# Expert stage of a two-layer block: the C product moved to GpSimd, chunks of two states, pair sums

## The chip, the cores and the metric

One core of a Trainium2 chip runs the whole program. The metric is the device time of one execution in microseconds (us). The engines are named as in the profile: PE (TensorE, with PEld for its weight loads), DVE (VectorE), ACT (ScalarE), POOL (GpSimd) and SP (SyncE, which issues the DMAs here).

## What is computed

Two layers in sequence on x of 4 x 512 tokens x 512 features. Each layer adds a gated state-space block (its input is a context sequence, its gate the normalized x) and then a gated feed-forward block. The first feed-forward block is a mixture of experts (8 experts, the two chosen by summed router scores, applied to all tokens); the second is a gated unit whose hidden part goes through a Hadamard transform. Cut to what matters here:

```
# state-space block, per batch b, channel e (512) and state n (16)
state = state * exp(delta[b,e,t] * A[e,n]) + (delta*u)[b,e,t] * B[b,n,t]
y[b,e,t] = sum_n state[n] * C[b,n,t] + D[e] * u[b,e,t]
# experts, on n(x) = layernorm(x), for the two chosen experts k
h = gelu(n(x) @ w1[k] + b1[k]);  out += rw[k] * (h @ w2[k] + b2[k])
```

## The kernel before

The program has four stages, each ended by a barrier over all engines: the state-space block of layer 0 (with the preparation of layer 1's), the expert stage, a short norm and gate stage, and the feed-forward block of layer 1. The change lies in the expert stage; in it PE computes layer 0's experts while DVE, ACT and PE also run the scans of layer 1's state-space block, whose result does not depend on the experts.

The expert stage is unrolled into 16 windows w: two halves of the tokens (1024 each), two experts each, four column groups of 512 hidden columns each. A window has eight up steps (12 matmuls of 128x512 each: operands are split into a high and a low fp16 part, three products), a gelu per up step on ACT (`gelu`), which writes the fp32 hidden block `h32` (two buffers) and its fp16 high part, a remainder per up step on DVE (`lo_hidden`), eight down steps on PE, each evacuated by DVE into x (`evac`), and two weight blocks whose high part ACT makes (`split_hi`) and whose remainder DVE makes (`lo_weights`). Up steps use PSUM banks 0 to 3, down steps 4 to 6, the state sums bank 7.

Beside it each window does one unit u of the scan: one batch and 128 channels, 16 states, 512 time steps. It is cut into four chunks of four states, 2048 elements per partition. Per chunk: four exponentials on ACT into `dA` (`exps`), the product with B on DVE into `st` (`b_times`), the scan on DVE in place (`scan`), the product with C on DVE in place (`times_c`), and 16 turns on PE that add the chunk into bank 7 (`sum_chunk`, behind a D step at the unit's first chunk). `copy_y` on ACT empties bank 7 and SP stores it. `dA` and `st` have two slots each. GpSimd makes only delta * u per unit.

The order on each engine is written out by hand in the loops; engines meet at counting semaphores, and an engine runs its own list strictly in order. SP loads in order too: per window the unit's inputs (`unit_load`), the second weight block, a store of y, the next first weight block; at each expert also biases and the B and C broadcasts (`bc_load`). DVE adds b2 to eight tiles in one go where an expert begins (line 1545). The order of DVE in a window is: B product, scan, C product of each chunk, with remainders, weights and evacuations between them.

In the first stage the same scan for layer 0 is already built in the other way: chunks of two states (1024 elements), the B product on PE into PSUM, the scan on DVE (line 1343) and the C product on GpSimd (line 1686).

Of the kernel before, what the change touches and what calls it, by code (L numbers as in the profile page):

```python
# [23 lines left out]
ND, NH = 3, 4  # L24
KC = DC // P
# [54 lines left out]
def build(nc, d):  # L80
# [10 lines left out]
    dA = sb("dA", [P, 2, CH, L])  # L91
    st = sb("st", [P, 2, CH, L])
# [80 lines left out]
    b2b = h32[:, 0]  # L173
# [45 lines left out]
    dA_ready = two("dA_ready")  # L219
    dA_free = two("dA_free")  # L220
    bx_ready = two("bx_ready")
    p_ready = two("p_ready")
    st_free = two("st_free")
# [43 lines left out]
    use_bank = {}  # L267
    HAD_STEPS = (1, 6, 10, 13, 22, 25, 28, 31)
# [4 lines left out]
    def _(sp):  # L273
# [203 lines left out]
        for hf in range(2):  # L477
# [4 lines left out]
            for i in range(2):  # L482
# [67 lines left out]
    def _(pe):  # L550
# [208 lines left out]
        def sum_chunk(m):  # L759

            u, c = m // NC, m % NC
            s2 = u % 2
            if c == 0:
                if u:
                    pe.wait_ge(y_out_ready, u)
                pe.wait_ge(pt_in1[s2], 16 * (u // 2) + 16)
                if u == 0:
                    pe.wait_ge(diag_ready, 1)
                for t in range(TT):
                    mm(bank[7][:, t * P:t * P + P], pt[:, s2, 0, t * P:t * P + P], diagD[:, u % ET, :],  # L770
                       start=(t == 0), stop=True, skip_group_check=True)
            pe.wait_ge(p_ready[c % 2], m // 2 + 1 + CR_TWO)
            for n in range(CH):
                for t in range(TT):
                    last = mm(bank[7][:, t * P:t * P + P], st[:, c % 2, n, t * P:t * P + P], ident[:, :],  # L775
                              is_transpose=True, start=False, stop=True, skip_group_check=True)
            last.then_inc(st_free[c % 2], 1)

        for hf in range(2):
            pe.wait_ge(xT_in, 32 * hf + 32)  # L780
            for i in range(2):
                for k in range(NG):
                    w = 4 * (2 * hf + i) + k
                    pe.wait_ge(w1_lo, w + 1 + CR_ONE)
                    for g in range(2):
                        for f in range(FT):

                            pe.wait_ge(h_full, 8 * w + 4 * g + f - 4 + 1 + CR_HID)
                            for kd in range(KD):
# [3 lines left out]
                            if g == 0 and f == 1 and w:  # L793
                                sum_chunk(4 * w - 1)
                            if g == 1 and f == 2:
                                sum_chunk(4 * w)
                    pe.wait_ge(w2_lo, w + 1 + CR_ONE)
                    for g in range(2):
                        pe.wait_ge(hid_lo, 8 * w + 4 * g + FT + CR_TWO)
                        for t in range(TT):  # L800
# [3 lines left out]
                            for f in range(FT):  # L804
                                last = mm3(bank[4 + n % 3][:, :], [hT[:, a, g, f, t * P:t * P + P] for a in range(2)],
                                           [w2g[:, a, f, :] for a in range(2)], f == 0, f == FT - 1)
                            last.then_inc(down_done, 1)
                            if n == 1:
                                sum_chunk(4 * w + 1)
                            if n == 6:  # L810
                                sum_chunk(4 * w + 2)
        sum_chunk(NC * NB * ET - 1)
# [60 lines left out]
    def _(act):  # L873
# [264 lines left out]
        def exp4(slot, delta, l, et, c):  # L1138

            for n in range(CH):  # L1140
                last = A(dA[:, slot, n, 1:], delta, ACT.Exp, scale=negA[l][:, et, CH * c + n:CH * c + n + 1])  # L1141
            return last

# [6 lines left out]
        def exps(b, et, c):  # L1150
            s, m = c % 2, 8 * b + 2 * et + c // 2
            if c == 0:
                act.wait_ge(pt_in1[et % 2], 16 * (2 * b + et // 2) + 16)
            act.wait_ge(dA_free[s], m + CR_ONE)
            exp4(s, pt[:, et % 2, 1, 1:], 1, et, c).then_inc(dA_ready[s], 1)

        def gelu(w, k, g, f):
# [4 lines left out]
            A(h32[:, f % 2], bank[f][:, :], ACT.Gelu_apprx_tanh, bias=b1s[:, k * FT + f:k * FT + f + 1], scale=1 / (S_X * S_W)).then_inc(h_full, 1)  # L1162
# [12 lines left out]
        def copy_y(u):  # L1175

            act.wait_ge(st_free[1], 2 * u + 2 + CR_ST)
            if u:
                act.wait_ge(y1_out, 16 * u)
            A(y1s, bank[7][:, :], ACT.Copy).then_inc(y_out_ready, 1)  # L1180

        split_hi(w1_in, 16, w1g[:, 0], stage, up_done, CR_UP, w1_hi)
        for j in range(NB):
            for k in range(NG):
                w = 4 * j + k
                exps(j, k, 0)
                exps(j, k, 1)
                split_hi(w2_in, 16 * w + 16, w2g[:, 0], stage, down_done, 8 * w + CR_DOWN, w2_hi)
                if k == 0:

                    act.wait_ge(b1_in, 16 * j + 16)
                    act.wait_ge(b2_used, j + 1 + CR_ONE)
# [6 lines left out]
                exps(j, k, 2)  # L1199
# [62 lines left out]
    def _(dve):  # L1262
# [239 lines left out]
        def b_times(b, et, c):  # L1502
            s, m = c % 2, 8 * b + 2 * et + c // 2
            if c == 0:
                dve.wait_ge(q1_ready, ET * b + et + 1)
# [284 lines left out]
```

## Time and profile before

| | |
|---|---|
| three runs | 2134.91, 2134.64, 2130.68 us (median 2134.64) |
| profiled execution | 2130.89 us, its span 2129.1 us |
| PE busy | 1910.1 us (90%) |
| DVE busy | 1551.5 us (73%) |
| ACT busy | 1054.3 us (50%) |
| POOL busy | 504.0 us (24%) |

The expert stage begins with the first up step at 712 us and ends where the next stage's first DVE instruction starts, at 1568 us. Busy time is read by stage, since the four stages have different limits. Instructions of one engine overlap in the records by some hundredths of a us, so costs are read from start to start of neighbours.

### The profile page before, as it was taken

The numbers are of one execution on the slowest core, as the hardware profiler recorded it, in microseconds if no ns is written. First come the engines' busy times: TensorE is split into PE (matmuls) and PEld (weight loads), VectorE is DVE, ScalarE is ACT, GpSimd is POOL, SyncE is SP. The second block draws the span as 40 slices with busy tenths as digits, with TensorE's granted clock in tenths as the row PEclk, the third lists the DMA queues.
The fourth block names the chain that finished last, engine by engine and source line by source line (L and its number), as shares of the span: only waits on it lengthen the run. The fifth ranks groups of instructions, "written<-read, shape, count | busy, mean of one in ns | idle before, by whom it ended". The sixth has DMA issues, their size and how long they took to land.

```text
span 2129.1 us, 26428 instructions
## 1 busy us (share of the span) xinstructions
PE 1910.1 (90%) x10514; PEld 1147.9 (54%) x10514; DVE 1551.5 (73%) x1321; ACT 1054.3 (50%) x1428; POOL 504.0 (24%) x222
## 2 busy tenths in 40 slices
PE   3998997998887699989998999999946999999999
PEld 1777776777686355545554555455523444444444
DVE  3777866866865799999999999999975545433333
ACT  3786686685774355545554555455523223312222
POOL 1689578468583000010000000100000000000000
PEclk8999998999997799999999999999967999999999
DMA  4113214214112811151125111511122111121111
GB/s 162 63 48 133 86 43 159 93 36 151 61 36 65 330 55 55 56 217 55 55 97 215 55 55 50 222 55 55 45 84 79 60 42 38 59 99 60 60 59 39
DMA packets 92574, 185.69 MB, mean 87 GB/s; under 512 B 10994, under 2 KB 27634, under 8 KB 88370
## 3 DMA queue, kind: packets, MB, share of 16 engines
q1 hardware_dynamic: 92466, 184.20, 24.8%
q8 instruction: 74, 1.21, 0.2%
q14 instruction: 34, 0.28, 0.0%
HBM read 152.32 MB, written 31.85 MB: 87 GB/s over the span
## 4 chain that ended last, share of the span: by engine, by line
PE 39%; DVE 39%; issue 7%; ACT 7%; POOL 5%; DMA 2%; SPq 1%; DVEq 0%; ACTq 0%; POOLq 0%
PE ps L755 25%; DVE st L1494 12%; DVE st L1509 6%; DVE st L1500 6%; PE ps L650 5%; DVE st L1343 3%; POOL st L1686 3%; DVE pool L1528 2%; PE ps L670 2%; DVE x_sb L1536 2%; DVE pool L1515 2%; PE ps L576 1%; ACT pool L1173 1%; POOL bc L1677 1%; ACT dA L1023 1%
## 5 line engine op out<-in xcount | busy, mean ns | idle before, releaser
L755 PE MATMUL ps<-pool 128*128 128x512 f16 x3840 | 849.5, 380 | 47.5 <-DVE x_sb L1536 21.9
L755 PEld LDWEIGHTS ps<-pool 128*128 128x128 f16 x3840 | 374.6, 98 | 495.0 <-DVE x_sb L1536 31.1
L1686 POOL TENSOR_TENSOR st<-st,bc 128x1024 f32<-128x1024 f32 x128 | 315.9, 2472 | 173.2 <-DVE st L1343 172.8
L1343 DVE TENSOR_TENSOR_SCAN st<-dA,ps 128x1024 f32<-128x1024 f32 x128 | 291.5, 2280 | 83.5 <-PE ps L670 72.8
L650 PEld LDWEIGHTS ps<-bc,x_sb 128*128 128x128 f32 x2048 | 260.2, 203 | 65.8 <-issue 48.0
L1494 DVE TENSOR_TENSOR_SCAN st<-dA,st 128x2048 f32<-128x2048 f32 x64 | 283.5, 4430 | 1.7
L650 PE MATMUL ps<-bc,x_sb 128*128 128x128 f32 x2048 | 271.8, 289 | 10.3 <-DVE st L1343 9.1
L1141 ACT ACTIVATE dA<-pt,negA 128x511 f32<-128x511 f32 x256 | 161.8, 709 | 194.0 <-DVE st L1494 182.1
L1737 POOL TENSOR_TENSOR pt<-pt 128x512 f32<-128x512 f32 x16 | 49.0, 3065 | 766.4 <-DMA pt<-prep 766.4
L1023 ACT ACTIVATE dA<-x_sb,negA 128x511 f32<-128x511 f32 x256 | 170.0, 713 | 82.6 <-DVE st L1343 82.2
L1162 ACT ACTIVATE pool<-ps,b1s 128x512 f32<-128x512 f32 x128 | 87.7, 686 | 190.1 <-DVE pool L1528 176.8
L1641 DVE SCALAR_TENSOR_TENSOR pool<-ps,bc 128x512 f32<-128x512 f32 x64 | 44.2, 691 | 186.4 <-ACT bc L1244 186.4
L755 PE MATMUL ps<-bc,pool 128*128 128x512 f16 x768 | 176.2, 379 | 1.8 <-DVEq L255 1.8
L755 PE MATMUL ps<-bc 128*128 128x512 f16 x768 | 176.2, 379 | 0.0
L1244 ACT ACTIVATE bc<-ps 128x512 f32<-128x512 f32 x64 | 38.2, 597 | 275.4 <-PE ps L755 275.3
L1500 DVE TENSOR_TENSOR st<-st,bc 128x2048 f32<-128x2048 f32 x64 | 146.7, 2292 | 0.0
L1509 DVE TENSOR_TENSOR st<-pt,bc 128x2048 f32<-128x2048 f32 x64 | 146.0, 2282 | 0.2
L775 PE MATMUL ps<-ident,st 128*128 128x128 f32 x1024 | 125.0, 276 | 17.4 <-DVE st L1500 17.3
L670 PE MATMUL ps<-ident,st 128*128 128x128 f32 x1024 | 134.5, 275 | 0.0
L775 PEld LDWEIGHTS ps<-ident,st 128*128 128x128 f32 x1024 | 115.4, 142 | 32.5 <-DVE st L1500 26.9
L755 PEld LDWEIGHTS ps<-bc 128*128 128x128 f16 x768 | 75.2, 98 | 90.6
L755 PEld LDWEIGHTS ps<-bc,pool 128*128 128x128 f16 x768 | 75.1, 98 | 89.9 <-issue 2.2
(143 smaller groups left out, 2006.8 us busy)
## 6 DMA issues: line engine op xcount, KB each, us to landing
pool<-in_w SPq DMA_DIRECT2D x33, 1024.0 KB, 5.4
bc<-bc SPq DMA_DIRECT2D x32, 1024.0 KB, 10.2
bc<-bc SPq DMA_DIRECT2D x32, 512.0 KB, 4.3
pool<-in_W1T SPq DMA_DIRECT2D x9, 1024.0 KB, 7.7
bc<-in_W3T SPq DMA_DIRECT2D x9, 1024.0 KB, 9.9
pt<-prep SPq DMA_DIRECT2D x16, 512.0 KB, 6.2
pool<-w2h SPq DMA_DIRECT2D x16, 512.0 KB, 4.8
pool<-in_inw SPq DMA_DIRECT2D x8, 512.0 KB, 3.8
```

Of the source, the lines that this page charges most:

```text
L650: last = mm(bank[2 * (m % 2) + n][:, k * P:k * P + P], qT[:, u % ET, k, :], diagB[:, NS * c + n, k, :], start=True, stop=True)
L670: last = mm(bk[:, k * P:k * P + P], h0[:, m % NH, n, k * P:k * P + P], ident[:, :], is_transpose=True, start=False, stop=True, skip_group_ ...
L755: ins = mm(out, wt[a], tok[b], start=(first and m == 0), stop=(last_k and m == 2))
L775: last = mm(bank[7][:, t * P:t * P + P], st[:, c % 2, n, t * P:t * P + P], ident[:, :], is_transpose=True, start=False, stop=True, skip_gr ...
L1023: last = A(dA0[:, m % ND, n, 1:], delta0[:, et, 1:], ACT.Exp, scale=negA[0][:, et, NS * c + n:NS * c + n + 1])
L1141: last = A(dA[:, slot, n, 1:], delta, ACT.Exp, scale=negA[l][:, et, CH * c + n:CH * c + n + 1])
L1162: A(h32[:, f % 2], bank[f][:, :], ACT.Gelu_apprx_tanh, bias=b1s[:, k * FT + f:k * FT + f + 1], scale=1 / (S_X * S_W)).then_inc(h_full, 1)
L1343: V.tensor_tensor_scan(flat(h0[:, m % NH]), flat(dA0[:, m % ND]), ps[:, o:o + 2 * L], 0.0, ALU.mult, ALU.add).then_inc(scan_done, 1)
L1494: V.tensor_tensor_scan(flat(st[:, s]), flat(dA[:, s]), flat(st[:, s]), 0.0, ALU.mult, ALU.add).then_inc(dA_free[s], 1)
L1500: V.tensor_tensor(st[:, s], st[:, s], bc[:, 1, CH * c:CH * c + CH, :], ALU.mult).then_inc(p_ready[s], 1)
L1509: V.tensor_tensor(st[:, s], pt[:, et % 2, 2:3, :].to_broadcast([P, CH, L]), bc[:, 0, CH * c:CH * c + CH, :], ALU.mult).then_inc(bx_ready[s ...
L1686: G.tensor_tensor(h0[:, m % NH, :, :], h0[:, m % NH, :, :], cb0[:, NS * c:NS * c + NS, :], ALU.mult).then_inc(c_done, 1)
```

## The change

The expert stage takes over the first stage's form. Chunks have two states instead of four, so a unit has eight. DVE writes the B product into PSUM (banks 6 and 7, one buffer) and the scan reads it from there; `dA` has four slots and the scan's output three. The product with C goes to GpSimd, in place; GpSimd waits, besides the scan, for the end of DVE's last instruction with two SBUF operands of the following chunk's step. In chunks 4, 5 and 6 of a unit GpSimd also adds the two states, so that PE has four turns there instead of eight. PE adds a chunk two steps later than it could at the earliest (`SUM_LAG`), after every second up or down step. Banks: up steps 0 and 1 (two instead of four), down steps 2 to 4, sums 5. DVE's order is one step per chunk; the bias b2 has buffers of its own and is added tile by tile, two tiles per window. ACT runs the exponentials of a window's chunks 4 to 7 and of the next window's chunks 0 to 3 behind the window's last weight block. Some semaphores and their initial counts go.

```diff
+ND1, NH1 = 4, 3
+    BANK_DOWN, BANK_Y, BANK_BX = 2, 5, 6
+    bx1 = v(ps, 512 * BANK_BX, NS * L, "p (n t) -> p n t", n=NS)
+    PAIRED, SUM_LAG = (4, 5, 6), 2
# SP
-                sp.wait_ge(st_free[1], 2 * (n - 2) + 2 + CR_ST)
+                sp.wait_ge(sum1_done, NCH * (n - 1))
-            sp.wait_ge(p_ready[c % 2], 8 * (b - 1) + 2 * (ET - 1) + c // 2 + 1 + CR_TWO)
+            if b:
+                sp.wait_ge(c1_done, NCH * (ET * b - 1) + 2 * c + 2)
# PE, sum_chunk
-            pe.wait_ge(p_ready[c % 2], m // 2 + 1 + CR_TWO)
-            for n in range(CH):
+            pe.wait_ge(c1_done, m + 1)
+            for n in range(1 if c in PAIRED else NS):
+        def sums_after(p):
+            if p % 2 and p // 2 - SUM_LAG + NCH * w >= 0:
+                sum_chunk(p // 2 - SUM_LAG + NCH * w)
# PE, up steps
-                            pe.wait_ge(h_full, 8 * w + 4 * g + f - 4 + 1 + CR_HID)
+                            n = FT * g + f
+                            pe.wait_ge(h_full, 8 * w + n - 2 + 1 + CR_HID)
-                                last = mm3(bank[f][:, :], [w1g[:, a, kd, f * P:f * P + P] for a in range(2)],
+                                last = mm3(bank[n % 2][:, :], [w1g[:, a, kd, f * P:f * P + P] for a in range(2)],
+                            sums_after(n)
# ACT
+        for c in range(ND1):
+            exps(c)
-                exps(j, k, 0)
-                exps(j, k, 1)
                 split_hi(w2_in, 16 * w + 16, w2g[:, 0], stage, down_done, 8 * w + CR_DOWN, w2_hi)
...
                 split_hi(w1_in, 16 * w + 32, w1g[:, 0], stage, up_done, 8 * w + 8 + CR_UP, w1_hi)
-                exps(j, k, 2)
-                exps(j, k, 3)
+                for c in range(NCH * w + ND1, min(NCH * w + ND1 + NCH, STEPS)):
+                    exps(c)
# DVE
-            V.tensor_tensor(st[:, s], st[:, s], bc[:, 1, CH * c:CH * c + CH, :], ALU.mult).then_inc(p_ready[s], 1)
+            if m:
+                dve.wait_ge(scan1_done, m)
+            V.tensor_tensor(bx1, pt[:, u % 2, 2:3, :].to_broadcast([P, NS, L]), bc[:, 0, NS * c:NS * c + NS, :], ALU.mult).then_inc(bx1_done, 1)
+            if m >= NH1:
+                dve.wait_ge(sum1_done, m - NH1 + 1)
+            V.tensor_tensor_scan(flat(h1[:, m % NH1]), flat(dA1[:, m % ND1]), flat(bx1), 0.0, ALU.mult, ALU.add).then_inc(scan1_done, 1)
+                    for c in range(NCH):
+                        m = NCH * w + c
+                        b_times(m)
+                        if c < FT:
+                            if c == 0:
+                                lo_weights(w2_hi, w + 1, w2g, w2_lo)
+                            if c in (1, 3):
+                                add_b2(w, 2 * k + c // 2)
+                            for f in ((2 * c - 1, 2 * c) if c else (0,)):
+                                lo_hidden(w, f // FT, f % FT)
+                        if c == FT:
+                            dve.wait_ge(b2_used, 2 * w + 2)
+                            lo_hidden(w, 1, FT - 1)
+                            lo_weights(w1_hi, w + 2, w1g, w1_lo)
+                        scan(m)
+                        if c >= FT:
+                            evac(w, 2 * (c - FT))
+                            if c < NCH - 1:
+                                evac(w, 2 * (c - FT) + 1)
+                    evac(w, 2 * FT - 1)
# POOL
+        def after_operands(m):
+            w, c = m // NCH, m % NCH
+            if m == STEPS:
+                return
+            if c < FT:
+                gp.wait_ge(hid_lo, NCH * w + 2 * c + 1 + CR_TWO)
+            elif c == FT:
+                gp.wait_ge(w1_lo, w + 2 + CR_ONE)
+            else:
+                gp.wait_ge(bx1_done, m + 1)
+        def times_c1(m):
...
+            gp.wait_ge(scan1_done, m + 1)
+            after_operands(m + 1)
+            h = h1[:, m % NH1, :, :]
+            ins = G.tensor_tensor(h, h, bc[:, 1, NS * c:NS * c + NS, :], ALU.mult)
+            if c in PAIRED:
+                own.link(ins)
+                ins = G.tensor_tensor(h1[:, m % NH1, 0, :], h1[:, m % NH1, 0, :], h1[:, m % NH1, 1, :], ALU.add)
+            ins.then_inc(c1_done, 1)
+        q1(0)
+        for m in range(STEPS):
+            times_c1(m)
+            if m % NCH == 4 and m // NCH + 1 < NB * ET:
+                q1(m // NCH + 1)
```

## Rows read from the trace of the kernel before

**Rows 1.** Page, part 1: busy time, share of the span, instructions

```profile
PE 1910.1 (90%) x10514; PEld 1147.9 (54%) x10514; DVE 1551.5 (73%) x1321; ACT 1054.3 (50%) x1428; POOL 504.0 (24%) x222
```

**Rows 2.** Busy time by stretches: stretch, length; us (instructions) per engine; clock, DMA

```profile
1000.00:1100.00 100.00, 96.10 (x508) 50.87 (x507) 97.14 (x58) 52.36 (x71) 3.86 (x2) 1.00 0.14 47
...
1700.00:1800.00 100.00, 100.00 (x481) 47.49 (x480) 48.78 (x78) 33.99 (x46) 0.00 (x0) 1.00 0.12 42
```

**Rows 3.** Chain of work in order of time: start us, us, what

```profile
874.26 2.21 DVE st L1509
876.56 4.42 DVE st L1494
...
926.47 4.73 DVE x_sb L1545 x7
```

**Rows 4.** Timeline of PE: start us, us, engine, line, operation, tiles, count [idle before]

```profile
836.32 1.05 PE L770 MATMUL ps<-yt,pt 128*128 128x128 f32 x8
837.21 1.91 PE L775 MATMUL ps<-ident,st 128*128 128x128 f32 x16
838.96 7.93 PE L755 MATMUL ps<-pool 128*128 128x512 f16 x36
846.73 1.91 PE L775 MATMUL ps<-ident,st 128*128 128x128 f32 x16
...
969.90 4.45 PE L755 MATMUL ps<-pool 128*128 128x512 f16 x12 [2.21 <-DVE x_sb L1536]
```

**Rows 5.** Timeline of DVE in one window

```profile
829.40 2.28 DVE L1500 TENSOR_TENSOR st<-st,bc 128x2048 f32<-128x2048 f32 x1
831.60 0.68 DVE L1528 SCALAR_TENSOR_TENSOR pool<-pool 128x512 f16<-128x512 f32 x1
832.20 2.28 DVE L1515 SCALAR_TENSOR_TENSOR pool<-pool 128x2048 f16<-128x2048 f32 x1
...
837.81 4.41 DVE L1494 TENSOR_TENSOR_SCAN st<-dA,st 128x2048 f32<-128x2048 f32 x1
842.15 1.69 DVE L1528 SCALAR_TENSOR_TENSOR pool<-pool 128x512 f16<-128x512 f32 x1
...
859.98 0.72 DVE L1536 SCALAR_TENSOR_TENSOR x_sb<-ps,coef,x_sb 128x512 f32<-128x512 f32 x1
```

**Rows 6.** GpSimd and DVE side by side: lines (ns min/median/max) and timeline rows

```profile
L1686 POOL TENSOR_TENSOR st<-st,bc x128: 2337/2366/3362, 60.2 to 663.8; 128x1024 f32<-128x1024 f32 x128
L1343 DVE TENSOR_TENSOR_SCAN st<-dA,ps x128: 2252/2286/2289, 57.7 to 661.5; 128x1024 f32<-128x1024 f32 x128
L1737 POOL TENSOR_TENSOR pt<-pt x16: 1274/2006/5305, 714.5 to 1481.1; 128x512 f32<-128x512 f32 x16
249.19 1.23 DVE L1293 TENSOR_TENSOR x_sb<-x_sb,pt 128x1024 f32<-128x1024 f32 x1
252.82 3.25 POOL L1686 TENSOR_TENSOR st<-st,bc 128x1024 f32<-128x1024 f32 x1 [6.86 <-DVE st L1343]
841.75 1.54 POOL L1737 TENSOR_TENSOR pt<-pt 128x512 f32<-128x512 f32 x1 [45.46 <-DMA pt<-prep]
```

**Rows 7.** Timeline of ACT between two windows

```profile
870.79 2.56 ACT L1141 ACTIVATE dA<-pt,negA 128x511 f32<-128x511 f32 x4 [8.07 <-DVE st L1494]
873.25 1.90 ACT L1173 ACTIVATE pool<-pool 128x2048 f16<-128x2048 f32 x1
875.17 1.28 ACT L1162 ACT_TABLE_LOAD   x1
```

**Rows 8.** Timeline at the stage's start and end

```profile
712.30 13.37 PE L755 MATMUL ps<-pool 128*128 128x512 f16 x48 [19.69 <-DMA pool<-xT]
725.23 0.69 ACT L1162 ACTIVATE pool<-ps,b1s 128x512 f32<-128x512 f32 x1
...
1566.42 0.35 SPq L446 DMA_DIRECT2D y<-yt  x1
1568.49 2.47 DVE L1475 BATCH_NORM_STATS2 bnst<-x_sb 128x6 f32<-128x512 f32 x4 [5.80 <-SPq L255]
```

More of the change, by code:

```diff
@@ L218, in build @@
     bc_in = [sem(f"bc_in{c}") for c in range(NC)]
[L219 to L223, printed above, removed]
+    dA1_done, bx1_done, scan1_done, c1_done, sum1_done = (sem(n) for n in ("dA1_done", "bx1_done", "scan1_done", "c1_done", "sum1_done"))
+    dA1_zero = sem("dA1_zero")
     diag_ready = sem("diag_ready")
@@ L804, in _ @@
                             for f in range(FT):
-                                last = mm3(bank[4 + n % 3][:, :], [hT[:, a, g, f, t * P:t * P + P] for a in range(2)],
+                                last = mm3(bank[BANK_DOWN + n % 3][:, :], [hT[:, a, g, f, t * P:t * P + P] for a in range(2)],
                                            [w2g[:, a, f, :] for a in range(2)], f == 0, f == FT - 1)
                             last.then_inc(down_done, 1)
[L808 to L812, printed above, removed]
+                            sums_after(2 * FT + n)
+        for m in range(STEPS - SUM_LAG, STEPS):
+            sum_chunk(m)
         end_phase(pe, 2)
@@ L1136, in _ @@
         end_phase(act, 1)
[L1138 to L1142, printed above, removed]
         def std(stats, done, n):
@@ L1147, in std, with exps @@
             A(rstd[:, :], mv[:, :, 1], ACT.Sqrt, bias=epsc[:, 0:1]).then_inc(done, 1)
-        def exps(b, et, c):
-            s, m = c % 2, 8 * b + 2 * et + c // 2
+        def exps(m):
+            u, c = m // NCH, m % NCH
             if c == 0:
-                act.wait_ge(pt_in1[et % 2], 16 * (2 * b + et // 2) + 16)
-            act.wait_ge(dA_free[s], m + CR_ONE)
-            exp4(s, pt[:, et % 2, 1, 1:], 1, et, c).then_inc(dA_ready[s], 1)
+                act.wait_ge(pt_in1[u % 2], 16 * (u // 2) + 16)
+            if m >= ND1:
+                act.wait_ge(scan1_done, m - ND1 + 1)
+            for n in range(NS):
+                last = A(dA1[:, m % ND1, n, 1:], pt[:, u % 2, 1, 1:], ACT.Exp, scale=negA[1][:, u % ET, NS * c + n:NS * c + n + 1])
+            last.then_inc(dA1_done, 1)
         def gelu(w, k, g, f):
@@ L1535, in evac, with add_b2 @@
                     xt = x_sb[:, HTILES * (1 - hf) + t, :]
-                    V.scalar_tensor_tensor(out=xt, in0=bank[4 + t % 3][:, :], scalar=cf(t), in1=xt, op0=ALU.mult, op1=ALU.add).then_inc(evac_done, 1)
+                    V.scalar_tensor_tensor(out=xt, in0=bank[BANK_DOWN + t % 3][:, :], scalar=cf(t), in1=xt, op0=ALU.mult, op1=ALU.add).then_inc(evac_done, 1)
+                def add_b2(w, t):
+                    dve.wait_ge(b2_in, 16 * j + 16)
+                    dve.wait_ge(evac_done, 8 * w + CR_EV)
+                    xt = x_sb[:, HTILES * (1 - hf) + t, :]
+                    V.scalar_tensor_tensor(out=xt, in0=b2b[:, i], scalar=cf(t, cbias), in1=xt, op0=ALU.mult, op1=ALU.add).then_inc(b2_used, 1)
@@ L1539, in _ @@
                 if j == 0:
                     dve.wait_ge(x_back, 32)
-                dve.wait_ge(b2_in, 16 * j + 16)
-                dve.wait_ge(evac_done, 32 * j + CR_EV)
-                for t in range(HTILES):
-                    xt = x_sb[:, HTILES * (1 - hf) + t, :]
-                    ins = V.scalar_tensor_tensor(out=xt, in0=b2b, scalar=cf(t, cbias), in1=xt, op0=ALU.mult, op1=ALU.add)
-                ins.then_inc(b2_used, 1)
-                dve.wait_ge(b2_used, j + 1 + CR_ONE)
                 for k in range(NG):
```

116 lines of the change are left out of this document (40 added, 76 removed).

## The prediction

> **What bounds the kernel now.** The page's first lines come first: TensorE (PE) is busy 90% of the span and VectorE (DVE) 73%, which names nobody, because the stages differ [rows 1]. The busy time by stretches separates them: inside the expert stage DVE is busy 97.1 of 100 us and PE 96.1, while in the last stage PE is at 100 and DVE at 48.8 [rows 2]. So two engines are nearly full, and the chain of work decides between them. In it the stage is DVE after DVE: one window (one column group, one state unit) begins with the B product at 874.26, the next, which opens an expert, with its bias adds at 926.47, so 52.2 us; the adds come on top, 4.73 us for seven of the eight [rows 3].
>
> PE's own need in a window comes from its timeline, start to start: 36 matmuls in 846.73 - 838.96 = 7.77 us, so one up or down step of 12 is 2.59; 16 turns of a chunk in 838.96 - 837.21 = 1.75, so 0.109 each; the D step 837.21 - 836.32 = 0.89 [rows 4]. Sixteen steps, four chunks and one D step: 41.4 + 7.0 + 0.9 = 49.3 us. DVE's need, start to start too: 2.20 for a two-input instruction of 2048 elements, 0.60 for the hidden remainder, 4.34 for the scan, 0.64 for an evacuation (0.72 less the 0.08 by which neighbours overlap) [rows 5]. Four chunks x (2.20 + 4.34 + 2.20) + 8 x 0.60 + 8 x 0.64 + 2 x 2.20 = 49.3; waits make it 52.2. One of them stands in the rows: a remainder of 1.69 instead of 0.68 us, because a GpSimd product ran beside it [rows 5, 6]. DVE is the bound, by less than 3 us over PE. That is the lid on any gain: freeing DVE makes PE the bound.
>
> **The change, part by part.** *C product off DVE.* Removes 4 x 2.20 = 8.8 us per window from DVE. GpSimd takes eight products of 1024 elements; the same shape in the first stage has a median of 2.37 us [rows 6]. Three pair sums and the delta product of 512 elements cost 1.27 each, the fastest row of that size [rows 6]: 8 x 2.37 + 4 x 1.27 = 24.0 us, half a window.
>
> *Smaller chunks.* Eight scans of 1024 elements out of PSUM are 2.29 us in the first stage, 2.21 without the overlap [rows 6]: 17.7. Eight B products now write PSUM. No row shows DVE writing two SBUF operands there; from below half of 2.20, 1.10; from above the first stage's 1.23 us for that size plus the 0.04 by which an evacuation from PSUM exceeds a remainder, 1.27 [rows 5, 6]. I take 1.20, near the 1.23: 9.6. With 4.8 + 5.1 + 4.4 for remainders, evacuations and weights, 2 x 0.68 for bias adds that now stand in every window, and seven handovers between B product and scan of 0.1 (the B product at 874.26 ends 0.1 before its scan) [rows 3, 5], DVE needs 43.7 us, against 49.3. The lump of bias adds ahead of an expert is gone.
>
> *PE.* Three of eight chunks have 4 turns instead of 8: 52 instead of 64 per window. 41.4 + 5 x 0.87 + 3 x 0.44 + 0.9 = 48.0 us. This is the new bound.
>
> *Two up banks instead of four.* Up step n waits for the gelu of n - 2, which has the 2.59 us of step n - 1; a gelu is 0.69 [rows 4, 8] and itself waits for DVE's remainder of n - 2. DVE handles two remainders per step of about 4.8 us (B product 1.2, two remainders 1.2, scan 2.2, handovers), PE needs 5.6 to 6.05 for two ups and a sum. So in the up half this wait is covered, with about 1 us to spare per step; uncovered it would come straight onto PE.
>
> *The tight place: from the last scan of a window to the third up step of the next.* ScalarE runs the exponentials of the next unit in order ahead of gelu. I count from the end of the last up step. ScalarE's gelu, copy and weights (3.5), then DVE's weight remainder (2.2) and ScalarE's first exponentials put scan 4 at about 6.3; scan 5, 6 and 7 follow in steps of about 4.95 (scan 2.21, two evacuations 1.3, B product 1.2, handovers), so scan 7 ends at about 23.3. Then on ScalarE two exponentials 1.3 (half of the 2.56 for four), weights 1.90, table load 1.28, gelu 0.69 [rows 7, 8] and some 0.3 of handovers: 28.8. PE reaches the third up step after 8 x 2.59 + 2 x 2.59 + the six sums 3.9 = 29.8. Cover: 1.0 us.
>
> *GpSimd beside DVE.* In the first stage 128 scans that read PSUM never exceeded 2.289 us although products ran beside them [rows 6], so a product beside a scan is free; beside a two-input instruction one of the two waits: DVE lost 1.01 us at 842.15, GpSimd 0.9 at 252.82 (3.25 instead of 2.37) [rows 5, 6]. The release points put each product at the start of a scan. A product outlasts it by 0.1 to 0.2 us, about the handover that the next B product waits for anyway: nothing in the up half. In the down half GpSimd has three paired chunks and the delta product, 3 x 3.7 + 1.3 = 12.4 us, in three gaps of scan plus two evacuations, 3 x 3.6 = 10.8. So some 1.6 us fall onto DVE or stay with GpSimd; against a cover of 1.0 I charge PE 0.4 us per window, between 0 (GpSimd waits) and 1.6 + the size of one add (DVE waits).
>
> The Trainium skill (SBUF — State Buffer, Who interferes with whom) says that of a two-input VectorE instruction and a reading GpSimd one the later to issue blocks entirely until the earlier ends. The 1.01 us at 842.15 agrees [rows 5, 6], but by that rule a B product that comes just after a product would lose 2.37 and not 1.01; two such meetings per window would be 4.7 less the cover, 3.7 on PE, and the sum 2122 us.
>
> *Queues.* SP keeps its order; the loads now wait for sums and C products instead of slots, and by the walk above the weight loads behind them are issued some 10 us ahead of their use. I cost this at nothing; at the three later experts the last broadcast waits for a product early in the next window, and the weights behind it could come 0 to 2 us late, 6 us in all at worst.
>
> *Start and end.* Two up banks let PE do only two of the four up steps that it did before the first gelu, which ends at 725.92 [rows 8]. PE then stands idle for some 5 us, and I charge the restart what the stage's first start cost after 19.7 us of idle time: 13.37 us for 48 matmuls instead of 4 x 2.59 = 10.4, so 3.0 [rows 4, 8]. After the last down step: GpSimd finishes chunk 6 (about 2.2), product 7 (2.4), its sum (0.9), copy 0.6 (a gelu of the same size has 0.69), store 2.07 (1566.42 to 1568.49) [rows 8]: 8.2.
>
> **The sum.** 725.9 + 3.0 + 16 x 48.0 - 5.2 (two ups done before) - 1.3 (last two sums, in the tail) + 16 x 0.4 = 1496.8; + 8.2 = 1505.0, where the next stage now begins at 1568.5. Gain 63.5 us. The profiled execution took 2130.9 us (span 2129.1 and 1.8 around it): 2067.4. The three runs lie between 2130.7 and 2134.9 with the median 3.7 above the profiled one, so I add 2: **2069**.
>
> **The rivals.** *PE waits at the tight place* (22%). If GpSimd's add holds the sixth B product for 1.27 and a product the seventh for 2.37, scan 7 is 3.6 late, PE waits 2.6 instead of 0.4: 2069 + 35 = 2104. If PE then runs slower after each wait, as after the 2.21 us of idle time at 969.90, where 12 matmuls took 4.45 and not 2.59 [rows 4], up to 1.9 more per window: 2134. For it: GpSimd's overfull down half. Against it: 1 us of the shift is covered, and where the two meet it may be GpSimd that waits, as at 252.82 [rows 6].
>
> *DVE remains the bound, slower* (7%). Place: every B product and remainder. If each of the twelve GpSimd instructions costs DVE the 1.01 us of 842.15 [rows 5], DVE needs 43.7 + 12.1 = 55.8 per window, 893 + 8 from 725.9 instead of 842.6: 58 more, 2190. It decides from (842.6 - 8) / 16 = 52.2 us per window, so from 0.7 us per GpSimd instruction. Against it: 128 undisturbed scans, and release points that lie after the two-input instructions. The skill's rule above would be its mechanism, were the releases late. Nothing changed at all (5%): DVE loses 0.6 to 0.75 per GpSimd instruction, about 2131 to 2139.
>
> **How the numbers follow.** Forecast 63%: between 2056 (no charge at the tight place, half the loss at the restart) and 2085 (1 us more per window, late weights). Waiting PE 22%: 2085 to 2127. Below 2056: 3%, if the turns or the tail are cheaper. Within 0.2%, about what a measurement of this kernel can tell from no change: 5%. Slower: 7%. Faster: 63 + 22 + 3 = 88%. The range of 8 in 10 takes the forecast's and most of the waiting PE: 2054 to 2110.
>
> **What would show it.** In the profile after: PE busy 98 to 99% in the stage and a window of 48 to 49 us; the chain there PE, no longer DVE; scans at 2.25 to 2.29; GpSimd products near 2.4 in the up half, longer in the down half; PE idle ahead of the third up step of a window on gelu. Wrong if B products or remainders are stretched by near 1 us throughout (the slower rival), if PE idles more than 2 us per window, or if the B product into PSUM lies outside 1.10 to 1.27.

## The result, and the profile of the changed kernel

| | before | after |
|---|---|---|
| median (4 runs each) | 2132.66 us | 2056.70 us (2056.12 to 2059.11) |
| profiled execution, its span | 2130.89, 2129.1 us | 2059.11, 2057.3 us |
| expert stage, first up step to next stage | 712.30 to 1568.49 | 712.36 to 1496.98 |

The ratio is 0.9646 [0.9629, 0.9663] (in brackets the 95% interval): 3.5% less time. The forecast was 2069 with a range of 2054 to 2110. Between the two profiled executions the gain is 71.8 us, of which the stage has 71.6 (856.2 - 784.6); 63.5 were forecast.

First the busy time of the engines over the whole span, as in [rows 1]:

```profile
PE 1879.9 (91%) x10322; PEld 1131.5 (55%) x10322; DVE 1446.2 (70%) x1385; ACT 1056.2 (51%) x1428; POOL 852.0 (41%) x398
```

Then by stretches, as in [rows 2]: 100 us of the stage, and one window of it.

```profile
1000.00:1100.00 100.00, 100.00 (x525) 53.10 (x523) 94.28 (x76) 55.36 (x76) 53.71 (x27) 1.00 0.28 98
...
1004.39:1052.40 48.01, 48.01 (x253) 25.66 (x252) 45.19 (x37) 27.31 (x38) 24.86 (x13) 1.00 0.18 61
```

PE is busy without a gap, at a granted clock of 1.00 (the level of 2.4 GHz), where it had 96.1 of 100 us; DVE went from 97.1 to 94.3, GpSimd from 3.9 to 53.7. A window takes 48.01 us instead of 52.2. The table of what PE waited for between 700 and 1500 us (in total, times, longest) says the same: two waits at the stage's start, two at its end, and none in between.

```profile
PE ps L761 <- DMA pool<-xT: 19.7, 1, 19.7
PE ps L761 <- ACT pool L1168: 5.5, 1, 5.5
PE ps L782 <- POOL sc L1753: 1.6, 1, 1.6
PE ps L782 <- POOL sc L1756: 0.2, 1, 0.2
```

DVE and then GpSimd in and around that window, by their timelines. Line 1506 is the B product, 1513 the scan, 1531 a hidden remainder, 1539 an evacuation, 1548 a bias add; 1753 is the product with C, 1756 the pair sum, 1731 the delta product. (In some of the experiments the lines are a few higher or lower.)

```profile
992.26 2.29 DVE L1513 TENSOR_TENSOR_SCAN sc<-sc,ps 128x1024 f32<-128x1024 f32 x1
...
1000.59 1.35 DVE L1506 TENSOR_TENSOR ps<-pt,bc 128x1024 f32<-128x1024 f32 x1
1002.02 2.29 DVE L1513 TENSOR_TENSOR_SCAN sc<-sc,ps 128x1024 f32<-128x1024 f32 x1
...
1005.53 2.28 DVE L1506 TENSOR_TENSOR ps<-pt,bc 128x1024 f32<-128x1024 f32 x1
1007.89 2.29 DVE L1513 TENSOR_TENSOR_SCAN sc<-sc,ps 128x1024 f32<-128x1024 f32 x1
...
1033.84 2.28 DVE L1513 TENSOR_TENSOR_SCAN sc<-sc,ps 128x1024 f32<-128x1024 f32 x1
1036.15 1.37 DVE L1506 TENSOR_TENSOR ps<-pt,bc 128x1024 f32<-128x1024 f32 x1
...
1043.78 1.22 DVE L1506 TENSOR_TENSOR ps<-pt,bc 128x1024 f32<-128x1024 f32 x1
1045.09 2.29 DVE L1513 TENSOR_TENSOR_SCAN sc<-sc,ps 128x1024 f32<-128x1024 f32 x1
```

```profile
1000.80 2.25 POOL L1731 TENSOR_TENSOR pt<-pt 128x512 f32<-128x512 f32 x1
1003.01 2.36 POOL L1753 TENSOR_TENSOR sc<-sc,bc 128x1024 f32<-128x1024 f32 x1
1005.45 1.27 POOL L1756 TENSOR_TENSOR sc<-sc 128x512 f32<-128x512 f32 x1
...
1034.07 2.37 POOL L1753 TENSOR_TENSOR sc<-sc,bc 128x1024 f32<-128x1024 f32 x1 [4.53 <-DVE pool L1531]
```

Two long meetings per window are to be seen. The delta product starts 0.21 us behind a B product and takes 2.25 instead of 1.27 us; the B product at 1005.53 starts 0.08 behind a pair sum and takes 2.28 instead of 1.22. Each time the later one waits until the earlier ends, to within 0.2 us: the pair sum ends at 1005.45 + 1.27 = 1006.72, 1.22 after that is 1007.94, and the B product's record ends at 1007.81. This agrees with the rule of the Trainium skill (SBUF — State Buffer, Who interferes with whom), here with 0.98 and 1.06 us. Most other B products meet the end of a product: the one at 1034.07 runs to 1036.44, 0.32 us longer than its scan, and the B product at 1036.15 takes 1.37. By line (ns, minimum, median and maximum), neither GpSimd's products nor the scans beside them are ever held, and B products are:

```profile
L1753 POOL TENSOR_TENSOR sc<-sc,bc x128: 2343/2357/2376, 733.6 to 1490.7; 128x1024 f32<-128x1024 f32 x128
```

```profile
L1513 DVE TENSOR_TENSOR_SCAN sc<-sc,ps x128: 2270/2280/2289, 727.4 to 1487.0; 128x1024 f32<-128x1024 f32 x128
L1506 DVE TENSOR_TENSOR ps<-pt,bc x128: 1218/1354/2284, 719.5 to 1485.6; 128x1024 f32<-128x1024 f32 x128
```

The tight place, from the last scan of a window to the third up step of the next, on ACT (two exponentials, weights, table load, gelu), and PE from the last up step's end (986.23) to that step:

```profile
1010.22 1.33 ACT L1160 ACTIVATE sc<-pt,negA 128x511 f32<-128x511 f32 x2 [4.54 <-DVE sc L1513]
1011.46 1.89 ACT L1179 ACTIVATE pool<-pool 128x2048 f16<-128x2048 f32 x1
1013.37 1.28 ACT L1168 ACT_TABLE_LOAD   x1
1014.66 0.69 ACT L1168 ACTIVATE pool<-ps,b1s 128x512 f32<-128x512 f32 x1
```

```profile
986.23 1.04 PE L782 MATMUL ps<-ident,sc 128*128 128x128 f32 x8
...
1004.39 0.60 PE L782 MATMUL ps<-ident,sc 128*128 128x128 f32 x4
...
1016.06 5.34 PE L761 MATMUL ps<-pool 128*128 128x512 f16 x24
...
1052.40 0.60 PE L782 MATMUL ps<-ident,sc 128*128 128x128 f32 x4
```

The gelu ends at 1015.35, PE starts the step at 1016.06: 0.71 us of cover.

### The profile page after: what moved, and what is told of

It reads as the page before. It is cut to its first block and busy times, and to the rows that moved or that the text cites. A ratio compares the mean times of both kernels' runs of the same rounds, so it can differ in the third digit from the quotient of the medians.

```text
span 2057.3 us, 26522 instructions
## 1 busy us (share of the span) xinstructions
PE 1879.9 (91%) x10322; PEld 1131.5 (55%) x10322; DVE 1446.2 (70%) x1385; ACT 1056.2 (51%) x1428; POOL 852.0 (41%) x398
## 5 line engine op out<-in xcount | busy, mean ns | idle before, releaser
L1753 POOL TENSOR_TENSOR sc<-sc,bc 128x1024 f32<-128x1024 f32 x128 | 301.9, 2358 | 378.0 <-DVE pool L1531 255.3
L1679 POOL TENSOR_TENSOR sc<-sc,bc 128x1024 f32<-128x1024 f32 x128 | 316.1, 2474 | 173.1 <-DVE sc L1349 172.7
L1349 DVE TENSOR_TENSOR_SCAN sc<-sc,ps 128x1024 f32<-128x1024 f32 x128 | 291.5, 2280 | 83.6 <-PE ps L676 73.7
L1513 DVE TENSOR_TENSOR_SCAN sc<-sc,ps 128x1024 f32<-128x1024 f32 x128 | 292.1, 2282 | 4.7 <-issue 0.4
L1160 ACT ACTIVATE sc<-pt,negA 128x511 f32<-128x511 f32 x256 | 163.7, 710 | 168.4 <-DVE sc L1513 151.0
L1032 ACT ACTIVATE sc<-x_sb,negA 128x511 f32<-128x511 f32 x256 | 169.9, 713 | 82.6 <-DVE sc L1349 82.2
L1506 DVE TENSOR_TENSOR ps<-pt,bc 128x1024 f32<-128x1024 f32 x128 | 184.5, 1441 | 18.0 <-DMA bc<-bc 14.3
L676 PE MATMUL ps<-ident,sc 128*128 128x128 f32 x1024 | 134.8, 276 | 0.0
L676 PEld LDWEIGHTS ps<-ident,sc 128*128 128x128 f32 x1024 | 118.8, 143 | 0.5 <-issue 0.5
L782 PE MATMUL ps<-ident,sc 128*128 128x128 f32 x832 | 111.8, 273 | 1.8 <-POOL sc L1753 1.6
L782 PEld LDWEIGHTS ps<-ident,sc 128*128 128x128 f32 x832 | 98.2, 140 | 23.6 <-POOL sc L1753 1.9
```

The lines of the kernel that those rows point to most:

```text
L676: last = mm(bk[:, k * P:k * P + P], h0[:, m % NH, n, k * P:k * P + P], ident[:, :], is_transpose=True, start=False, stop=True, skip_group_ ...
L782: last = mm(bk[:, t * P:t * P + P], h1[:, m % NH1, n, t * P:t * P + P], ident[:, :], is_transpose=True, start=False, stop=True, skip_group ...
L1032: last = A(dA0[:, m % ND, n, 1:], delta0[:, et, 1:], ACT.Exp, scale=negA[0][:, et, NS * c + n:NS * c + n + 1])
L1160: last = A(dA1[:, m % ND1, n, 1:], pt[:, u % 2, 1, 1:], ACT.Exp, scale=negA[1][:, u % ET, NS * c + n:NS * c + n + 1])
L1349: V.tensor_tensor_scan(flat(h0[:, m % NH]), flat(dA0[:, m % ND]), ps[:, o:o + 2 * L], 0.0, ALU.mult, ALU.add).then_inc(scan_done, 1)
L1506: V.tensor_tensor(bx1, pt[:, u % 2, 2:3, :].to_broadcast([P, NS, L]), bc[:, 0, NS * c:NS * c + NS, :], ALU.mult).then_inc(bx1_done, 1)
```

## The experiments

All are edits of the changed kernel. Each was timed against the kernel before on the same chip (median 2132.0 to 2133.7 us); ratios are to that. "Theory" in the expectations is the prediction's: DVE is freed, PE is the new bound, and GpSimd costs DVE little because it is released behind DVE's two-operand instructions.

| run | median us | ratio |
|---|---|---|
| no pair sums | 2079.41 | 0.9749 [0.9733, 0.9765] |
| no release | 2195.93 | 1.0296 [1.0279, 1.0313] |
| release by the B product alone | 2201.42 | 1.0326 [1.0309, 1.0343] |
| C product on DVE | 2144.87 | 1.0055 [1.0038, 1.0071] |
| ACT 1.9 us later | 2076.99 | 0.9741 [0.9726, 0.9756] |
| all eight chunks paired | 2107.78 | 0.9882 [0.9867, 0.9897] |
| four chunks paired | 2051.89 | 0.9629 [0.9616, 0.9642] |
| four up banks at the start | 2057.10 | 0.9647 [0.9634, 0.9661] |
| DVE pairs four chunks | 2074.86 | 0.9727 [0.9711, 0.9743] |
| the same, GpSimd pairs four | 2077.54 | 0.9739 [0.9722, 0.9755] |
| DVE pairs two, GpSimd four | 2060.66 | 0.9658 [0.9642, 0.9674] |
| DVE pairs three, GpSimd four | 2070.77 | 0.9701 [0.9685, 0.9717] |

**Is PE the bound? No pair sums.**

```diff
-    PAIRED, SUM_LAG = (4, 5, 6), 2
+    PAIRED, SUM_LAG = (), 2
```

> Part undone: no chunk is summed in pairs, so PE has 64 turns per window again (12 x 0.109 = 1.31 us more) and GpSimd has no adds. Theory (PE is the bound at 48.0 us per window, and every turn counts in full): a window of 49.3 us, 16 x 1.31 = 21 us more than the changed kernel's 2056.7, so 2078 us. Rival (DVE and GpSimd, not PE, set the pace in the down half): no more than 2060, or even less, as GpSimd loses 3 x 1.27 us per window there.

22.7 us more than the changed kernel, 1.42 per window, for 12 more turns of 0.109 (1.31). PE stays full while DVE gets emptier (89.7 against 94.3):

```profile
1000.00:1100.00 100.00, 100.00 (x540) 55.05 (x539) 89.70 (x74) 56.43 (x78) 41.25 (x19) 1.00 0.22 74
```

Here every turn taken off PE is time, and the three pair sums are 23 of the 76 us gained.

**Is it the release? None at all.**

```diff
             gp.wait_ge(scan1_done, m + 1)
-            after_operands(m + 1)
```

> Part undone: GpSimd starts each C product as soon as the scan has ended, without waiting for the end of VectorE's two-operand instructions. Theory (the release keeps the two apart; a two-operand instruction that comes second waits to the end of GpSimd's): GpSimd and the next B product become free at the same moment; in chunks 0 to 3 the B product loses up to 2.3 us, in chunks 4 to 7, behind two evacuations, about 1.0 and in three of them another 1.27: 4 x 2.2 + 4 x 1.0 + 3 x 1.27 = 16.6 us on VectorE, 43.7 + 16.6 = 60 us per window, 2056.7 + 16 x 12 = 2250 us. Rival (GpSimd is the one that waits, so the release is idle): 2057 us, with GpSimd products of 4 to 5 us.

139 us lost, so slower than the kernel before. The direction is the theory's, the size is less than expected. In the stretch DVE is full and PE is not:

```profile
1000.00:1100.00 100.00, 90.28 (x457) 47.11 (x455) 99.04 (x64) 51.74 (x70) 50.99 (x19) 0.96 0.14 48
```

What one meeting looks like, GpSimd and DVE side by side:

```profile
1014.57 1.23 DVE L1506 TENSOR_TENSOR ps<-pt,bc 128x1024 f32<-128x1024 f32 x1
...
1014.62 3.40 POOL L1752 TENSOR_TENSOR sc<-sc,bc 128x1024 f32<-128x1024 f32 x1 [6.37 <-DVE sc L1513]
...
1015.71 2.84 DVE L1548 SCALAR_TENSOR_TENSOR x_sb<-sc,cbias,x_sb 128x512 f32<-128x512 f32 x1
```

Both start at the scan's end; the product comes 0.05 us later and waits out the B product (3.40 instead of 2.36). At 1015.8 it gets in, and the next instruction of DVE, a bias add that takes 0.74 undisturbed, waits out the product, which ends at 1018.0: it loses 2.10 us. The release moves the product under the scan, which reads only one operand from SBUF (the exponentials; the B product lies in PSUM). Scans never stretched here either: 2.272 to 2.289 us over 128 of them.

**Released too early: by the B product alone.** Between B product and scan stand two or three remainders, weights or bias adds in the first five steps of a window; the release of the changed kernel waits for the last of them. In the other three steps nothing changes.

```diff
-            if c < FT:
-                gp.wait_ge(hid_lo, NCH * w + 2 * c + 1 + CR_TWO)
-            elif c == FT:
-                gp.wait_ge(w1_lo, w + 2 + CR_ONE)
-            else:
-                gp.wait_ge(bx1_done, m + 1)
+            gp.wait_ge(bx1_done, m + 1)
```

> Half of the release: GpSimd waits only for the end of the next B product, so in the up half its product meets the hidden remainders instead of the scan. Theory: a remainder loses up to 2.37 us per chunk; a step on VectorE is 1.2 + 2.4 + 1.2 + 2.3 + 0.2 = 7.3 us against PE's 5.6 to 6.05, in five of eight steps: some 5 us per window, 2057 + 80 = 2137 us. Rival (what VectorE loses there is its own idle time of 1.35 us per step and what remains is covered): at most 2070 us.

As bad as no release, 145 us instead of the 80 expected. Now the product meets the remainders; that of the weights takes nearly twice its time at the median (ns):

```profile
L1518 DVE SCALAR_TENSOR_TENSOR pool<-pool x33: 2291/4359/4453, 699.6 to 1604.6; 128x2048 f16<-128x2048 f32 x33
```

A release that is two or three instructions early is worth nothing here: it has to be the last two-operand instruction ahead of the scan. Why it cost 145 and not 80 us was not taken apart.

**Is it the C product that frees DVE?** It goes back to DVE in the new order (chunks of two, two up banks, no pair sums), ahead of the next chunk's scan:

```diff
-    PAIRED, SUM_LAG = (4, 5, 6), 2
+    PAIRED, SUM_LAG = (), 2
# DVE, in the loop over chunks
+                        if m:
+                            times_c1(m - 1)
                         scan(m)
...
+        times_c1(STEPS - 1)
# POOL
-            times_c1(m)
...
+                gp.wait_ge(scan1_done, m + 1)
                 q1(m // NCH + 1)
```

> The main part undone alone: the C product is back on VectorE, in the new chunks, order, banks and bias places; GpSimd only makes the delta product; no pairs. Theory (taking the C product off VectorE is what gives the gain): VectorE needs 43.7 + 8 x 1.2 = 53.3 us per window against PE's 49.3, so 2057 + 16 x 5.3 = 2142 us, near the kernel before. Rival (the new order, the smaller chunks and the spread bias adds give the gain): PE stays the bound, at 49.3 us per window, 2078 us.

The gain is gone: 0.6% slower than the kernel before. DVE is the bound again, with C products of 1.22 us, and PE waits for evacuations:

```profile
1000.00:1100.00 100.00, 94.13 (x494) 50.60 (x493) 97.81 (x84) 51.32 (x69) 2.56 (x2) 0.98 0.17 58
```

Against the run without pair sums, which has this product on GpSimd and else the same chunks and banks, moving it gives 65 us. The smaller chunks, the new order, the fewer banks and the spread bias adds together bring nothing without it; none of them was tried alone.

**How much cover is there at the tight place?** ACT makes the high part of the second weight block twice, so that its gelu comes some 1.9 us later in every window but the first.

```diff
+                if w:
+                    act.wait_ge(w2_in, 16 * w + 16)
+                    act.wait_ge(down_done, 8 * w + CR_DOWN)
+                    own.link(A(w2g[:, 0].rearrange("p k f -> p (k f)"), stage.rearrange("p k f -> p (k f)"), ACT.Copy, scale=S_W))
                 split_hi(w2_in, 16 * w + 16, w2g[:, 0], stage, down_done, 8 * w + CR_DOWN, w2_hi)
```

> A cost added at the tight place: ScalarE makes the high part of the second weight block twice at the start of each window but the first, 1.9 us more ahead of the first gelu. Theory (the cover there is about 0.7 us: in the changed kernel the gelu ends at 1015.35 and PE comes to the third up step at 1016.06): PE waits 1.9 + 0.1 - 0.7 = 1.3 us in each of 15 windows, 20 us, 2077 us. Rival (more cover than that, since VectorE and ScalarE catch up elsewhere): 2057 to 2060. If PE runs slower after each wait: up to 2100.

Measured 2077.0: 20.3 us more for 15 windows. PE's timeline shows the wait ahead of the third up step, 1.13 us, near 1.9 - 0.7 = 1.2:

```profile
1020.06 5.35 PE L761 MATMUL ps<-pool 128*128 128x512 f16 x24 [1.13 <-ACT pool L1168]
```

So the cover is 0.7 us, and at this place nothing but that stands between the changed kernel and a PE that waits. The 24 matmuls after the wait took 5.35 against 5.34 without one.

**More of a good thing: pair all eight chunks.**

```diff
-    PAIRED, SUM_LAG = (4, 5, 6), 2
+    PAIRED, SUM_LAG = tuple(range(8)), 2
```

> All eight chunks of a unit are summed in pairs on GpSimd: PE needs 41.4 + 8 x 0.44 + 0.9 = 45.8 us per window, GpSimd 8 x 3.65 + 1.27 = 30.5. Theory (an add that outlasts the scan meets the next two-operand instruction, and VectorE waits; it has 4.3 us per window to spare): five more adds cost VectorE 5 x 1.27 = 6.4, so 50 us per window, VectorE the bound, 2057 + 33 = 2090 us. Rival (GpSimd waits, PE remains the bound): 45.8 us, 2057 - 35 = 2022 us.

51 us slower than the changed kernel, though PE has 20 turns less per window; the theory had said 33. In the up half the pair sum falls out of the scan: it waits out the B product, and then DVE's remainder waits out the pair sum. GpSimd and DVE by their timelines, then the stretch:

```profile
1004.00 1.37 DVE L1506 TENSOR_TENSOR ps<-pt,bc 128x1024 f32<-128x1024 f32 x1
1004.36 2.13 POOL L1756 TENSOR_TENSOR sc<-sc 128x512 f32<-128x512 f32 x1
...
1005.28 1.75 DVE L1531 SCALAR_TENSOR_TENSOR pool<-pool 128x512 f16<-128x512 f32 x1
```

```profile
1000.00:1100.00 100.00, 94.03 (x456) 46.39 (x456) 96.95 (x72) 54.16 (x73) 67.04 (x34) 0.97 0.16 53
```

**One chunk more: pair chunk 3.** Its sum runs at the start of the down half, where evacuations (one operand in SBUF, one in PSUM) follow the scan.

```diff
-    PAIRED, SUM_LAG = (4, 5, 6), 2
+    PAIRED, SUM_LAG = (3, 4, 5, 6), 2
```

> Chunk 3 is summed in pairs too; its product runs beside scan 4 and two evacuations, which is long enough for the add. Theory: PE has 0.44 us less per window and no new wait, 2056.7 - 7 = 2050 us. Rival (GpSimd is overfull in the down half, 16 us of work in 14.4 us of room, so VectorE loses 1.27 us more and the cover of 0.7 at the tight place is gone): 2057 to 2066 us.

The fastest of all: 2051.89 us, 4.8 less than the changed kernel by the medians. The two were not timed side by side, and the intervals of the ratios overlap (0.9616 to 0.9642 and 0.9629 to 0.9663), so the gain is likely and not certain. Inside, a window is 47.61 us (turns at 1004.76 and 1052.37) instead of 48.01, PE full and DVE at 95.5:

```profile
1000.00:1100.00 100.00, 100.00 (x519) 52.50 (x518) 95.54 (x76) 55.74 (x76) 55.65 (x29) 1.00 0.33 122
```

**Four up banks in the first window**, to save PE's wait for the first gelu (which reads the same banks):

```diff
-                            pe.wait_ge(h_full, 8 * w + n - 2 + 1 + CR_HID)
+                            back = 4 if w == 0 and n in (4, 5) else 2
+                            if w or n >= 4:
+                                pe.wait_ge(h_full, 8 * w + n - back + 1 + CR_HID)
...
-                                last = mm3(bank[n % 2][:, :], [w1g[:, a, kd, f * P:f * P + P] for a in range(2)],
+                                last = mm3(bank[n if w == 0 and n < 4 else n % 2][:, :], [w1g[:, a, kd, f * P:f * P + P] for a in range(2)],
```

> In the first window alone the up steps use four banks (the down banks are still free), so PE does four up steps ahead of the first gelu as in the kernel before. Theory (the two up banks cost 5.2 us of work that comes later and 3.0 us of slow restart at the stage's start, nothing elsewhere): 2056.7 - 8.2 = 2048.5 us. Rival (the start is bound by the first weight block and the scans, or the restart is slow anyway): 2054 to 2057 us.

The theory missed: 2057.1, no different from the changed kernel, as the rival had it (2054 to 2057). The wait for the gelu shrinks from 5.53 to 1.59 us, but PE then meets the first sum before GpSimd has made its first product, and the 24 matmuls behind that wait take 7.03 instead of 5.34 us:

```profile
733.34 1.10 PE L782 MATMUL ps<-ident,sc 128*128 128x128 f32 x8 [3.11 <-POOL sc L1755]
734.27 7.03 PE L761 MATMUL ps<-pool 128*128 128x512 f16 x24
```

The stage lasts 782.3 us (709.76 to 1492.08) instead of 784.6; 2.3 us do not show against runs that differ by 3 to 5.

**Pair sums on DVE**, 0.6 us each, in four variants: chunks 0, 1, 2 and 7 on DVE (GpSimd keeps 4 to 6, or 3 to 6), chunks 0 and 1, or 0, 1 and 7 (GpSimd 3 to 6). The edit for two:

```diff
-    PAIRED, SUM_LAG = (4, 5, 6), 2
+    PAIRED, SUM_LAG = (3, 4, 5, 6), 2
+    DPAIR = {0: 0, 1: 1}
# DVE, behind b_times(m): pair(m - 2)
+        def pair(m):
+            if m >= 0 and m % NCH in DPAIR:
+                dve.wait_ge(c1_done, m + 1)
+                V.tensor_tensor(h1[:, m % NH1, 0, :], h1[:, m % NH1, 0, :], h1[:, m % NH1, 1, :], ALU.add).then_inc(pair_done, 1)
# PE, sum_chunk
+            if c in DPAIR and m < STEPS - 1:
+                pe.wait_ge(pair_done, len(DPAIR) * u + DPAIR[c] + 1)
...
+            for n in range(1 if c in PAIRED or (c in DPAIR and m < STEPS - 1) else NS):
```

> Further pairs, but added by VectorE instead of GpSimd: chunks 0, 1, 2 and 7 of a unit, each two steps after its scan, behind that step's B product; chunks 4 to 6 stay with GpSimd. Theory (PE is the bound, VectorE has some 1.3 us idle per step in the up half, and its add of 512 elements costs 0.6 where GpSimd's costs 1.27 and blocks): PE needs 46.3 us per window, VectorE 2.4 more than now; 2057 - 16 x 1.7 = 2030 us if all of it shows, 2044 if the add in step 4 uses up the cover of 0.7 at the tight place. Rival (VectorE becomes the bound again): 2057 us or more.

> As before with chunk 3 summed by GpSimd as well, so all chunks are pairs: PE needs 45.8 us per window, VectorE about 46.1 and the cover at the tight place shrinks with PE's window. Theory: VectorE and PE both full, 46.5 us at best, 2057 - 24 = 2033 us; more likely VectorE bound near 47, 2041 us. Rival (the tight place decides): 2050 us or more.

> VectorE adds chunks 0 and 1 only (steps 2 and 3, where it idles), GpSimd chunks 3 to 6; chunks 2 and 7 stay single. PE needs 41.4 + 6 x 0.44 + 2 x 0.87 + 0.9 = 46.7 us per window. Theory: nothing is added at the tight place, so 2057 - 16 x 1.3 = 2036 us. Rival (VectorE or GpSimd hold PE up): 2045 us or more.

> As the one before with chunk 7 added by VectorE in step 1 of the next window, which has the bias add too: PE needs 46.3 us per window. Theory: 2057 - 16 x 1.7 = 2030 us, up to 2037 if PE waits for that add (about 0.4 us). Rival (VectorE holds PE up in steps 1 to 3): 2045 us or more.

All four came out at the rival's times: two such sums cost 8.8 us against GpSimd's four alone, three 18.9, four 25.7, and four beside GpSimd's three cost 18.2 against the changed kernel. (Where DVE and GpSimd pair four each, the rival named the tight place; in that run PE waited mostly for evacuations instead, 25.9 of 31.0 us between 800 and 1400 us.) Four turns per chunk (0.44 us) leave PE, 0.6 come onto DVE, and DVE passes PE at once. With two, the stretch and what PE waited for between 800 and 1400 us:

```profile
1000.00:1100.00 100.00, 98.04 (x502) 50.50 (x500) 96.96 (x79) 54.96 (x76) 56.15 (x29) 1.00 0.30 106
```

```profile
PE ps L763 <- DVE x_sb L1549: 7.7, 13, 0.7
PE ps L763 <- ACT pool L1173: 5.6, 13, 0.5
```

PE now waits for DVE's evacuations and for the gelu of the tight place in every window, 1.0 us in all. Besides handovers DVE has only two gaps there, waits for ACT at that place, 0.64 us for the weights and 0.43 for the hidden high part, and a window takes 48.04 us, though PE needs only 46.7. Without the two sums DVE would need some 48.04 - 1.2 = 46.8 us by this estimate, 1.2 less than PE's 48.0 in the changed kernel. So that one is PE's by a narrow margin: some 1.2 us more of DVE per window and it is DVE's again.

## Why the prediction was right, and where it was off

*DVE is the bound, the C product frees it, PE takes over at 48.0 us.* Right: the window is 48.01 us, PE full; with the C product back on DVE the gain is gone, and PE's turns count one for one.

*GpSimd beside the scan is free, released late.* Right, and the releases carry it: without them, or with early ones, the kernel is 3% slower than before. That is the slower rival (2190, "were the releases late") in the flesh, at 2196 and 2201 us; it did not come because the releases stand where they do. That the times are so near is partly luck: the rival had 1.01 us for each of twelve GpSimd instructions, while without the release some of DVE's instructions lost 2.1 us and others, as the weight remainders, nothing. And "nothing in the up half" was not quite so: the tail of a product costs most B products some 0.13 us (median 1354 ns against 1218).

What makes the scan free is the other part of the change. In the kernel before the scan read both operands from SBUF, and a delta product beside it took 5.30 us, about what was left of the scan and 1.27 more; the chain and GpSimd's timeline:

```profile
1333.84 4.42 DVE st L1494
...
1334.01 5.30 POOL L1737 TENSOR_TENSOR pt<-pt 128x512 f32<-128x512 f32 x1 [63.59 <-DMA pt<-prep]
```

With the B product in PSUM the scan has one SBUF operand. The C product on GpSimd beside the old scan was not tried.

*B product into PSUM, 1.10 to 1.27 us, taken 1.20.* Its undisturbed duration is 1.22 us; the scan behind the one at 1043.78 starts 1.31 later with the handover of 0.1. Held.

*The tight place.* The walk counted from the end of the last up step, where the next sum starts, at 986.23. Scan 4 starts 6.03 us later, at 992.26 (6.3 in the walk), scan 7 (1007.89) ends 23.9 later (23.3), the gelu ends 29.1 later (28.8), PE is there after 29.83 (29.8). The walk held to some 0.6 us with all contention in it.

*The charge of 0.4 us per window, 6.4 in all: the step that failed.* The prediction let some 1.6 us of GpSimd's overhang fall onto DVE or stay with GpSimd, against a cover of 1.0, and took 0.4 from between. Measured, the overhang splits: 1.06 onto a B product, 0.98 onto GpSimd's own delta product, which nobody is waiting for. The cover that was left was 0.7, and PE waits for nothing. Over the stage DVE lost 128 x (1.44 - 1.22) = 28 us in B products (mean of line 1506 in the page, 1441 ns), 1.8 per window, all of it under PE.

*DVE's need, 43.7 us.* Under-sized, without effect on the time. Its busy time in a window is 45.2, the 1.8 us of held B products among it, and it waits 1.1 us for ACT at the tight place. So the 4.3 us that the prediction left between DVE and PE are not to be had, as the pair sums on DVE show: 1.2 us more there and DVE sets the window.

*Start and end.* The restart cost 13.34 us for 48 matmuls, as charged (13.37). The tail was sized at 8.2 and took 6.3 (from 1490.69, where PE has done its last down step and the sum behind it, to the next stage at 1496.98): GpSimd had finished chunk 6 after 0.15 us instead of 2.2.

```profile
1490.84 0.66 PE L782 MATMUL ps<-ident,sc 128*128 128x128 f32 x4 [0.15 <-POOL sc L1756]
1493.14 1.09 PE L782 MATMUL ps<-ident,sc 128*128 128x128 f32 x8 [1.65 <-POOL sc L1753]
...
1496.98 2.47 DVE L1481 BATCH_NORM_STATS2 bnst<-x_sb 128x6 f32<-128x512 f32 x4 [5.94 <-SPq L255]
```

*The sum.* 1505.0 was forecast for the next stage, 1496.98 came: 6.4 (charge) + 1.9 (tail) - 0.3 (PE's work ahead of the tail ends at 1490.69, without the charge at 1490.4 in the sum) = 8.0. So the profiled execution should have taken 2067.4 - 8.0 = 2059.4 and took 2059.1. The 2 us added for the median had the wrong sign: this run is the slowest of its four, 2.4 above their median. Of the 12.3 us between 2069 and 2056.7, 8.3 are thus the stage and 4.0 the step from one run to the median.

*How near the edge.* 2056.7 lies at the lower end of the forecast's own band, 2056 to 2085. The prediction says what that end stands for, no charge at the tight place and half the loss at the restart, but these take only 6.4 + 1.5 off 2069, which makes 2061. By its own terms the result lies below the band, on the side to which it gave 3% (the turns or the tail cheaper; the tail was). The mechanism held; that the number still fell inside the band owes something to an end drawn too low.

*The signs it named.* The window, the full PE and the scans came as said. Two did not come: GpSimd's products do not get longer in the down half (2.343 to 2.376 us for all 128; the delta product does), and PE does not idle ahead of the third up step.

*The Trainium skill's rule* (SBUF — State Buffer, Who interferes with whom) *in the prediction.* Its mechanism holds in every meeting shown here, to within some 0.2 us: the later one waits to the end of the earlier. The 2122 us worked out with it do not hold: no B product came close behind the start of a product (2.28 us is the longest of 128, and 1.22 + 2.37 would be 3.59); they met a pair sum or a product's last tenths.

**Open.** Which engine gets in when both are ready was not settled: with no release GpSimd got in after one DVE instruction, while in the kernel before a delta product that started at 1378.87 took 4.74 us, behind a C product and three remainders. Nor was it tried why the first stage ends 2 to 3 us earlier in some runs (the expert stage began at 709.76 in one, at 712.36 in another).

## What to carry to other kernels

When two engines are nearly full, find what each needs per window from start-to-start times; the gain of freeing one ends at the other, here at 48.0 us of 52.2. Work moved to GpSimd costs DVE little (here 1.8 us per window) if it is released behind DVE's last instruction with two SBUF operands and fits under one that reads a single one; released two or three instructions early, the move loses 3% instead of gaining 3.5%. Then look at what the second engine has left before giving it more: two pair sums of 0.6 us on DVE took turns off PE and made the kernel 8.8 us slower.

## What the runs showed of the hardware that was not expected

- A meeting costs both sides in turn: GpSimd's product 1.04 us behind a B product, then DVE's next instruction 2.10 us behind the product (the run without release). One stretched instruction in [rows 5] looked like a price of 1.0 us.
- DVE writes a product of two SBUF operands into PSUM in 1.22 us per 1,024 elements, what the same product takes into SBUF (C products of 1.22 us in the run with C on DVE).
- Waits of some 1.1 us in every window (the run with ACT 1.9 us later) left PE's granted clock at 1.00 and the next matmuls at 5.35 us for 24; in the run without release, with waits for DVE of up to 6.3 us, the stretch has 0.96, and 12 matmuls after a wait of 6.1 us took 5.30 us.
